# One block of alignment and experts: borders and constants of the first stage set elsewhere, and another order between path and experts

## The edit

In the first stage, the lane constants that VectorE computed in one block after the fifth group are computed in two blocks, after the third and the fourth; the border of the distance ring is written by ScalarE (`wave_border`) and no longer by VectorE; four cost steps instead of two stand ahead of the last group's squares; TensorE does four more idle matmuls (2 and 2) near the start. Between path and experts, ScalarE lays the second sequence's path cells right after the walk (`cells_second`: per half and kind of row, three activations over 1024 columns) and VectorE no longer does it later; `gated` of the second sequence moves ahead of its first alignments; two more buffers take centred tokens; the last six `centred` of the first sequence stand ahead of the last squares; the matmuls of `invert(0)` that don't need the pads are done ahead of them; TensorE does 10 and 14 matmuls without use (`fill`); the store of the second token group moves from GpSimd's queue to SyncE's, behind the stores of centred tokens; shares and choices change their order.

```diff
+        def home(t):
+            return t % (NX + 2) if t < TB else t % NX
...
+            sp.dma_start(out_v[1], x[:, GT:2 * GT, :]).then_inc(s_out[1], 16)
...
-            tokens_out(1)
...
+            for i in range(NG - 1):
                 squares_by_token(i)
                 if i + 2 < NG:
                     stats(i + 2)
-            dedge = flat[:, dlo:dlo + DR * CS * W1].rearrange("p (n w) -> p n w", w=W1)[:, :, 0]
-            v.wait_ge(s_tr, CH * NG)
-            link(v.memset(dedge, 0.0))
-            link(v.tensor_scalar(dedge, dedge, edge, None, ALU.add))
+                if i == 2:
+                    lane_classes()
+                if i == 3:
+                    lane_columns()
+
+            v.wait_ge(s_edge, 1)
...
-            for s in range(0, 2):
+            for s in range(0, EARLY):          # EARLY = 4
                 step(s)
             squares_by_token(NG - 1, (0, 1))
-            step(2)
+            step(EARLY)
             squares_by_token(NG - 1, (2, 3))
...
+            v.scalar_tensor_tensor(spans[:, 0, :, :], limits[:, :, 0, :, 1], -1.0, limits[:, :, 1, :, 1],
+                                   ALU.mult, ALU.subtract).then_inc(s_span, 1)
+            v.tensor_tensor(spans[:, 1, :, :], limits[:, :, 0, :, 1], limits[:, :, 1, :, 1], ALU.subtract).then_inc(s_span, 1)
...
-            cells(1, 0, lambda: (ids(0), scales(0)))
-            cells(1, 1)
-            lay_shares(0)
-            choose(1, lambda: shares_by_tile(0))
+            ids(0)
+            choose(1, lambda: (scales(0), lay_shares(0)))
+            shares_by_tile(0)
...
+            def wave_border():
+
+                act.wait_ge(s_tr, CH * NG)
+                dedge = flat[:, dlo:dlo + DR * CS * W1].rearrange("p (n w) -> p n w", w=W1)[:, :, 0]
+                nc.scalar.activation(dedge, counting[:, 0:DR * CS], ACT.Identity, scale=0.0,
+                                     bias=edge).then_inc(s_edge, 1)
...
                 if i == NG - 1:
                     roots(i)
+                    wave_border()
...
+            def cells_second():
+
+                act.wait_ge(s_span, 2)
+                act.wait_ge(s_one, 1)
+                act.wait_ge(s_late, 7)
+                n = 0
+                for half in range(2):
+                    for k, rows in enumerate((pmain, prest)):
+                        if n:
+                            act.wait_ge(s_pa, n)
+                        nc.scalar.activation(offspan, ticks[:, :], ACT.Abs, scale=2.0,
+                                             bias=spans[:, 0, half, k:k + 1]).then_inc(s_off, 1)
+                        act.wait_ge(s_off, 2 * n + 1)
+                        nc.scalar.activation(offspan, offspan, ACT.Relu, bias=spans[:, 1, half, k:k + 1]).then_inc(s_off, 1)
+                        act.wait_ge(s_off, 2 * n + 2)
+                        nc.scalar.activation(rows[:, 1, half * HT:(half + 1) * HT], offspan, ACT.Relu, scale=-1.0,
+                                             bias=onecol[:, 0:1]).then_inc(s_pa, 1)
+                        n += 1
+
+            cells_second()
...
-            for t in range(10, TB, 2):
+            for t in range(10, TB):
                 centred(t)
-                centred(t + 1)
-                if t < TB - 2:
-                    squares(10 + (t - 10) // 2)
-            for t in range(12, TB):
+            for t in range(10, TB):
                 squares(t)
             root(0)
+            nc.scalar.activation(gates[:, 0:1], eps[:, :], ACT.Exp)
+            shares(0)
             members_turned(0)
-            shares(0)
...
+            act.wait_ge(s_out[1], 16)
             copy_in(0)
...
             gate()
+            for _ in range(WARM // 4):
+                nc.tensor.matmul(psum[:, 3, 0:P], ident[:, :], ident[:, :], start=True, stop=True)
             for n in range(B):
                 context(n)
+            for _ in range(WARM // 4):
+                nc.tensor.matmul(psum[:, 3, 0:P], ident[:, :], ident[:, :], start=True, stop=True)
...
+            def fill(n):
+                pe.wait_ge(s_x1, 12)
+                for _ in range(n):
+                    nc.tensor.matmul(psum[:, 3, :], pmain[:, 0, 0:P], sm[:, 0, 0, 0:C], start=True, stop=True)
+
             def invert(b):
 
-                pe.wait_ge(s_oneh, b + 1)
+                pe.wait_ge(s_numl, b + 1)
+                if b:
+                    pe.wait_ge(s_oneh, b + 1)
                 sets = sets_of(b)
                 for i in range(KT):
...
+                if b == 0:
+                    fill(10)
+                    pe.wait_ge(s_oneh, 1)
+                for e in range(LAST):
+                    ins = nc.tensor.matmul(psum[:, 7, 0:JT], padhot[:, e, :], padset[:, e, :],
+                                           start=False, stop=(e == LAST - 1))
                 ins.then_inc(s_inv, 1)
...
             invert(0)
-            for t in range(TB, TB + TB // 2):
+            for t in range(TB, NT):
                 gated(t)
...
             align(16)
             align(17)
-            for t in range(TB + TB // 2, NT):
-                gated(t)
+            fill(14)
             turn(0)
```

More of the change, by code:

```diff
@@ L157, in flamingo_block @@
         HT = T // 2
+        spans = sb("row_spans", [P, 2, 2, 2])
         ticks = sb("ticks", [P, HT], F16)
@@ L176, in flamingo_block @@
         eps = sb("eps", [P, 1])
+        onecol = sb("one_column", [P, 1])
         gates = sb("gates", [P, 2])
@@ L185, in flamingo_block, with stored, normal @@
         x2 = stagef[:, :].rearrange("p (n c) -> p n c", c=C)
+        def home(t):
+            return t % (NX + 2) if t < TB else t % NX
+        def stored(t):
+            return sum(home(u) == home(t) for u in range(t + 1))
+        def normal(t):
+            return x2[:, home(t), :] if home(t) < NX else work[:, home(t) - NX, :]
         st6 = sb("st6", [P, NT, 6])
@@ L193, in flamingo_block @@
         tmpq = work[:, 2, 0:3 * NS].rearrange("p (k s) -> p k s", k=3)
+        offspan = work[:, 0:2, :].rearrange("p k c -> p (k c)")
         held = work[:, 2:4, :].rearrange("p k c -> p (k c)").bitcast(F16).rearrange("p (k c) -> p k c", k=2)
@@ L296, in flamingo_block @@
         s_eps = sem("eps_set")
+        s_one = sem("one_set")
         s_edge = sem("wave_border_set")
@@ L348, in flamingo_block @@
         s_p = sem("path_cells")
+        s_pa = sem("path_cells_second")
+        s_span = sem("row_spans")
+        s_off = sem("ticks_off_span")
         s_lim = sem("row_limits")
@@ L368, in flamingo_block @@
         s_oneh = sem("slots_one_hot")
+        s_numl = sem("slot_numbers_laid")
         s_inv = sem("slots_inverted")
@@ L374, in flamingo_block @@
         s_scale = sem("tile_shares")
-        s_x2 = [sem(f"x2_stored{h}") for h in range(NX)]
+        s_x2 = [sem(f"x2_stored{h}") for h in range(NX + 2)]
         s_xi = [sem(f"tile_gathered{h}") for h in range(UX)]
@@ L414, in flamingo_block @@
         CONSTS = 14
-        AHEADS = 5
         WARM = 10
@@ L419, in flamingo_block @@
         CG_AT = 0
+        EARLY = 4
         RING = (4, 5, 0, 1, 2, 3)
@@ L426, in flamingo_block @@
         COUNTS = (7, 6)
+        RANKS = ((6, 3 * G * TB), (7, 2 * P))
         def bank(t):
@@ L495, in x2_out @@
                 sp.wait_ge(s_xn2, t + 1)
-                sp.dma_start(x2_d[b][(t % TB) * P:(t % TB + 1) * P, :], x2[:, t % NX, :]).then_inc(s_x2[t % NX], 16)
+                sp.dma_start(x2_d[b][(t % TB) * P:(t % TB + 1) * P, :], normal(t)).then_inc(s_x2[home(t)], 16)
             for t in range(TB):
                 x2_out(t)
+            sp.dma_start(out_v[1], x[:, GT:2 * GT, :]).then_inc(s_out[1], 16)
             sp.wait_ge(s_xi[1], 16)
@@ L635, in gather @@
                     pool.wait_ge(s_ids, b + 1)
[L636 to L639, removed]
+                    for t in range((b + 1) * TB - (NX if b else NX + 2), (b + 1) * TB):
+                        pool.wait_ge(s_x2[home(t)], 16 * stored(t))
+                    pool.wait_ge(s_out[0], 16)
                     pool.wait_ge(s_sq, UX)
@@ L688, in _ @@
             v.memset(eps[:, :], EPS).then_inc(s_eps, 1)
+            v.memset(onecol[:, :], 1.0).then_inc(s_one, 1)
             def borders():
@@ L782, in _, with lane_classes, lane_columns @@
                 stats(i)
-            for i in range(AHEADS):
+            def lane_classes():
+                v.wait_ge(s_const, CONSTS)
+                v.tensor_copy(columns[:, :], counting[:, 1:W1])
+                link(v.tensor_scalar(third[:, :], thirds[:, :], 0.0, None, ALU.is_ge))
+                link(v.tensor_reduce(cls, third[:, :], AX.X, ALU.add))
+                link(v.scalar_tensor_tensor(cls, cls, -3.0, thirds[:, 0:1], ALU.mult, ALU.add))
+                link(v.tensor_scalar(cls, cls, 3.0, None, ALU.add))
+                link(v.tensor_scalar(leave, cls, 2.0, None, ALU.is_equal))
+                link(v.tensor_tensor(size, cls, leave, ALU.add))
+                link(v.tensor_scalar(size, size, 1.0, 0.5, ALU.add, ALU.mult))
```

(49 more changed lines are left out.)

## The computation

```python
def align(small, large):                   # 154 context rows, 2048 normalised tokens
    D = sqrt(max(|a|^2 + |b|^2 - 2 a @ b.T, 0))
    R = dtw_cost(D)                        # R[i,j] = D[i,j] + min(R[i-1,j], R[i,j-1], R[i-1,j-1])
    path = backtrack(R)                    # from the last cell to the first
    return zeros_like(large).at[path.j].add(small[path.i])

x = x + tanh(g_xattn) * vmap(align)(ctx, layernorm(x))
h = layernorm(x)
w, sel = top_k(h @ gate_w.T, 2); w = softmax(w)
x = x + tanh(g_ffn) * sum_e w_full[:, e] * (h @ expert_w[e].T)
```

## Where the time went without the edit

| | |
|---|---|
| median of 3 runs | 621.41 us (620.58 to 621.87) |
| profiled execution, its own time | 620.15 us |
| its span | 618.3 us |
| TensorE matmuls busy | 470.4 us (76%) |
| VectorE busy | 285.5 us (46%) |
| ScalarE busy | 241.6 us (39%) |
| GpSimd busy | 237.3 us (38%) |
| chain that ended last: PE, DVE, DMA, issue | 55%, 31%, 6%, 4% |

### Profiler output for the unedited kernel

The page is one execution under the profiler, slowest core; times in us unless marked ns, Lnnn a source line. Parts: engine busy times, 40 slices in busy tenths (PEclk is TensorE's granted clock), DMA queues, the critical chain, the costliest instruction groups (busy, mean ns, idle before and its releaser), DMA issues.

```text
span 618.3 us, 7831 instructions
## 1 busy us (share of the span) xinstructions
PE 470.4 (76%) x2124; PEld 277.6 (45%) x2124; DVE 285.5 (46%) x1523; ACT 241.6 (39%) x446; POOL 237.3 (38%) x226
## 2 busy tenths in 40 slices
PE   7999585667000001848999999999999999999994
PEld 6999564434000001325455544444444444444441
DVE  6768899999988885999951400000000000000000
ACT  4557774545300000583778332222222222222221
POOL 5550230000000000004443456668666865766643
PEclk8999988767555555877999999999999999999998
DMA  8964368510060003466978857787778876877864
GB/s 292 344 214 137 88 180 241 154 27 2 0 256 16 1 1 142 167 242 222 282 188 265 268 104 138 138 165 139 123 142 160 143 138 128 152 138 137 146 103 57
DMA packets 56438, 92.41 MB, mean 149 GB/s; under 512 B 19285, under 2 KB 19285, under 8 KB 56237
## 3 DMA queue, kind: packets, MB, share of 16 engines
q0 software_dynamic: 18016, 43.00, 36.5%
q1 hardware_dynamic: 33853, 40.51, 19.8%
q10 hardware_dynamic: 4528, 8.41, 4.0%
HBM read 50.68 MB, written 41.21 MB: 149 GB/s over the span
## 4 chain that ended last, share of the span: by engine, by line
PE 55%; DVE 31%; DMA 6%; issue 4%; ACT 3%; ACTq 0%; SPq 0%; POOL 0%; POOLq 0%; DVEq 0%
PE psum L1693 41%; PE psum L1678 5%; DVE met L925 5%; DVE waves L839 4%; DVE tokens L928 3%; DVE tokens L863 3%; PE psum L1468 2%; DMA dist_rows<-work 2%; DVE shf L830 2%; DVE tokens L842 2%; DVE tokens L987 2%; PE psum L1620 2%; DVE tokens L833 2%; DMA tokens<-in_x_dram 1%; DMA tokens<-x_rows,gather_ids 1%
## 5 line engine op out<-in xcount | busy, mean ns | idle before, releaser
L1693 PE MATMUL psum<-big,tokens 128*128 x624 | 280.7, 593 | 0.0
L1693 PEld LDWEIGHTS psum<-big,tokens 128*128 128x128 f32 x624 | 112.6, 190 | 112.7 <-issue 112.7
L643 POOL DMA_INDIRECT tokens<-x_rows,gather_ids x78 | 79.1, 1014 | 45.3 <-DVE add_ids L1129 14.3
L656 POOL DMA_INDIRECT out_dram<-work,add_ids x40 | 63.2, 1580 | 54.4 <-DMA out_dram<-work,add_ids 23.2
L656 POOL DMA_INDIRECT out_dram<-prow,add_ids x38 | 59.9, 1577 | 45.3 <-DMA out_dram<-prow,add_ids 11.0
L663 POOL DMA_DIRECT2D out_dram<-tokens x2 | 1.8, 910 | 171.6 <-DVE tokens L987 171.6
L1402 ACT ACTIVATE work<-psum,tile_shares 128x512 f32<-128x512 f32 x40 | 27.5, 686 | 99.1 <-PE psum L1693 93.5
L1402 ACT ACTIVATE prow<-psum,tile_shares 128x512 f32<-128x512 f32 x38 | 26.0, 686 | 92.1 <-PE psum L1693 92.1
L1363 ACT ACTIVATE stage<-tokens,nm 128x512 f32<-128x512 f32 x32 | 21.6, 713 | 98.3 <-DVE tokens L987 98.2
L1678 PEld LDWEIGHTS psum<-ident,tokens 128*128 128x128 f32 x312 | 39.3, 143 | 38.6 <-issue 35.9
L1589 PE MATMUL psum<-side,work 128*128 128x2 f32 x8 | 1.9, 356 | 70.7 <-DVE work L946 70.7
(11 more groups left out here) (315 smaller groups left out, 617.9 us busy)
## 6 DMA issues: line engine op xcount, KB each, us to landing
tokens<-in_x_dram SPq DMA_DIRECT2D x16, 1024.0 KB, 10.7
stage<-in_L_ffn_expert_w_dram ACTq DMA_DIRECT2D x8, 1024.0 KB, 6.0
x_rows<-stage SPq DMA_DIRECT2D x32, 256.0 KB, 2.4
out_dram<-tokens SPq DMA_DIRECT2D x6, 1024.0 KB, 7.8
tokens<-dist_rows SPq DMA_DIRECT2D x52, 64.0 KB, 2.2
dist_rows<-work SPq DMA_DIRECT2D x16, 160.0 KB, 2.0
out_dram<-tokens POOLq DMA_DIRECT2D x2, 1024.0 KB, 5.1
dist_rows<-prow SPq DMA_DIRECT2D x5, 256.0 KB, 9.4
```

The costliest lines, as they stand in the source:

```text
L643: pool.indirect_dma_start(out=xin[:, n % UX, :], out_offset=None, in_=x2_d[b][:, :], in_offset=bass.IndirectOffsetOnAxis(ap=gids[:, b, j:j ...
L656: pool.indirect_dma_start(out=out_d.rearrange("b t c -> (b t) c"), in_=yout(n), in_offset=None, out_offset=bass.IndirectOffsetOnAxis(ap=ai ...
L1693: ins = nc.tensor.matmul(psum[:, UP + n % UP, :], xinT[:, n % UX, c, :], expT[:, bass.ds(own, 1), c, :].rearrange("p o d -> p (o d)"), sta ...
```

## Expected

The prediction took the chain of waits as the bound, with TensorE running the 78 expert tiles without a gap. 1.9 us (first stage) plus 2.2 us (between path and experts) made 4.1 us, so 617.3 us, range 614.0 to 620.6.

## On the chip

Run time stayed within half a per cent, down by 0.31%.

The changed kernel takes 620.27 us (median of 20 runs, 616.79 to 622.52); the kernel before takes 621.35 us (20 runs, 619.77 to 623.84). The two medians lie 1.1 us apart; the ratio on record for these runs, by which this document goes, is 0.9969 with a 95% interval of 0.9955 to 0.9983: faster by 0.31%, about 1.9 us (1.1 to 2.8 us), where 4.1 us were forecast. The profiled execution after took 619.70 us, its span is 617.8 us, 0.5 us less than before. Times inside a kernel are read from one profiled execution each.

A forecast was written before the change was run, and what follows sets the result against it.

The forecast's parts named there:

- a tile that starts earlier ends the kernel earlier by as much: Expert tiles: TensorE does all 78 without a gap, so an earlier tile start shortens the kernel by the same amount.
- the sum: Whole kernel: 1.9 us from the first stage plus 2.2 us between path and experts, 4.1 us, so 617.3 us.
- First stage: 1.9 us forecast: 50 to 66 us: of 4.25 us for constants, 1.9 us return, as TensorE's 116 matmuls take 14.1 us at the earlier pace.
- That the constants cost nothing in earlier groups: First stage: VectorE is idle 4.65 of 16 us in earlier groups, so the moved constants should cost nothing; TensorE becomes the limit.
- Between path and experts: 2.2 us forecast: Walk to experts: first gather about 2 us earlier, first turn about 1.5 us earlier with a faster clock; 2.2 us counted.
- The pieces: Between path and experts: twelve ScalarE activations at 1.2 us each, first gather about 2 us earlier, last stores hardly holding it.
- The other side, 623.5 us: Between path and experts: centred tiles 4 us late, gather waits for the last store, idle matmuls at half clock; slower 0.06.

## Looking back

### Why the prediction was right about the direction and wrong about the size

**The outcome and its cause.** The kernel is about 1.9 us faster because its expert tiles begin earlier: the second tile's matmuls start at 289.78 us instead of 293.01 us in the profiled runs. It is not 4.1 us faster for two reasons. The lead is smaller than forecast: over eight profiled runs the two changed places are worth about 0.9 and 1.5 us on the mean, 2.4 us together. And TensorE then meets a wait that moves along only in part: the transposes of the 12th tile, the first of the second sequence, stand in its order ahead of the 11th tile's matmuls and need a gather that is late. In the profiled runs the lead was 3.24 us at the 10th tile and 0.34 us at the last. With nothing changed but the order of those two on TensorE, the new kernel took 617.5 us, 0.9944 (0.9924 to 0.9964) of the time before instead of 0.9969 (0.9955 to 0.9983); with four stores held back until that gather had landed it took 617.58 us, 0.9942 (0.9923 to 0.9960). Two edits that have only that wait in common give the same 1.6 us, though their intervals overlap that of the change a little.

**The step that failed: "a tile that starts earlier ends the kernel earlier by as much".** The prediction took it that the 78 expert tiles run without a gap. In the profile before there was a gap of 1.01 us at the 12th tile, and the sum made no use of it. An engine that waits 1 us for a transfer has reached the transfer's own time already; what brings the engine there earlier lengthens the wait by as much as the transfer does not move along. Here the wait grew by 1.26 us, to 2.27 us, and the clock fell with it: behind the idle time the granted clock was 0.50, the lower level of 1.2 GHz, from 342.4 to 345 us, where the kernel before had 1.00 behind its wait, and the transposes and matmuls behind the wait took 5.88 us instead of 4.26 us (durations as the timeline gives them). Of the lead of 3.24 us that is 1.26 us for the wait and 1.62 us for the clock.

**How far the gather moved along.** It was issued 2.6 us earlier than before (334.15 against 336.74 us) and took 8.27 us instead of 7.65 us, so it landed 2.0 us earlier, while TensorE came to it 3.2 us earlier. It was slow in both kernels: four stores of 1 MB had gone out on another queue ahead of it, by 4.4 us in the new kernel and by 3.9 us in the old, and the DMA engines were fully taken (share 1.04 and 1.03 of the stretch from 336 to 345 us). With the stores held back it took at most 4.05 us. The Trainium skill says on its page "DMA: Bandwidth & Descriptors", section "Issuing engines are not separate DMA queues", that transfers of all issuing engines run on the same 16 DMA engines and interleave; the traces here agree: behind stores issued by SyncE a gather issued by GpSimd took twice the time that it took without them.

**What the two changed places were worth.** The two kernels and six variants of them were profiled once each; the variants have one part of the change alone, or an edit against the wait, or both. Over these eight runs:

| stretch | without that part of the change | with it | difference of the means |
|---|---|---|---|
| start to the first cost step that needs the last distances | 76.67 to 77.92 us (4 runs) | 75.17 to 77.37 us (4 runs) | 0.9 us |
| matmuls that turn the walk's stops into limits, to the second tile's matmuls | 52.63 to 53.02 us (3 runs) | 51.10 to 51.75 us (5 runs) | 1.5 us |

From the 10th tile's matmuls to the 32 matmuls behind the 11th tile, where the wait stands, it took 8.53 us in the kernel before, 11.38 us in the kernel after, 11.37 us with the first stage's part alone and 9.39 us with the order between path and experts alone. In the four runs with the 12th tile's transposes put behind the 11th tile's matmuls or the stores held back it took 8.34 to 8.49 us.

**First stage: 1.9 us forecast, about 0.9 us measured.** The kernel before with this part alone took 620.19 us against 620.71 us, a ratio of 0.9986 (0.9971 to 1.0002), with a wait of 2.14 us at the 12th tile in it; the table has 0.9 us for this part ahead of that wait. This term is the second step that failed, mis-sized from the start: it counted the 116 matmuls of the stretch from 50 to 66 us at the pace of an earlier one, 132 in 16 us, but TensorE was busy for 14.94 of these 16 us, so 1.06 us was all that could be closed there, and the full stretch now holds 127. Nor is the hole in every run of the old first stage: in the kernel before with the 12th tile's transposes put behind the 11th tile's matmuls the same stretch holds 126 matmuls, without a gap. That the constants cost nothing in earlier groups, and that TensorE is then the limit in that stretch, holds.

What the sum left out has two sides. The four further idle matmuls, for which nothing was counted, came with a granted clock of 1.00 from 10 to 20 us, where it was 0.83; the first 16 transposes took 1.75 us instead of 3.53 us and the first products started at 14.21 us instead of 16.18 us, 1.97 us earlier. And that lead was given back by another transfer. The chain of waits of the kernel after shows it (start us, us, what):

```profile
28.02 10.62 DMA dist_rows<-work
...
38.73 0.68 ACT work L1251
39.41 0.02 issue
39.43 0.63 ACT work L1260
40.06 1.92 ACT big L1241 x4
...
42.52 0.21 DVE inverse_roots L765
...
43.78 4.65 PE psum L1514 x32
```

A store of distances, issued at 28.02 us, lands at 38.64 us among transfers that keep the DMA engines full (share 1.02 from 20 to 36 us). ScalarE waits for it, then copies the transposed tokens late, and TensorE's products of that group start at 43.78 us. VectorE follows ScalarE in this chain, so the constants that it now computes in these groups don't cause the delay. In the kernel before the same store was issued at 29.99 us and landed at 37.74 us; with the first stage's part alone it was issued at 27.78 us and landed at 37.48 us. So TensorE gained 1.97 us at the start and 1.06 us at the hole that closed, and lost 1.68 us idle from 36 to 50 us: 1.35 us in sum, and the first cost step that needs the last distances came 1.33 us earlier (75.89 instead of 77.22 us). The lead of this pair is thus in part luck: it owes more to the idle matmuls, to which the sum gave nothing, than to the hole, from which the sum expected all. That the late store causes the idle stretch is read from traces and no run was made for it; in the changed kernel with the four stores held back, where the first products started late, at 17.64 us, TensorE had no gap from 36 to 66 us.

**Between path and experts: 2.2 us forecast, 1.9 us by the trace of this pair, 1.5 us on the mean of the eight runs.** Counted from the matmuls that turn the walk's stops into limits (239.99 us before, 238.68 us after), the second tile's matmuls start after 51.10 us instead of 53.02 us. The pieces held: the twelve activations by which ScalarE lays the second sequence's path cells took 1.15 us each against the 1.2 us estimated, and the first gather left 2.1 us earlier. ScalarE's first centring came 2.1 us late, but with the last six centrings ahead of the squares the last centred tile of the first sequence went out by 273.0 us instead of 275.2 us. With this part alone, the kernel took 620.27 us against 620.75 us, 0.9985 (0.9969 to 1.0001), with the wait at the 12th tile 1.85 us long. The two parts alone make 0.9986 x 0.9985 = 0.9971, the change as a whole 0.9969: they add up, and each has the wait in it.

**The other side, 623.5 us, did not come.** It took ScalarE to be 4 us late with every centred tile, so that the last store holds the first gather, and the 14 idle matmuls to run at half clock. ScalarE was late by 2.1 us at the first tile and had caught up at the last; the 14 idle matmuls ran in 3.19 us at nearly full clock (0.97 from 273 to 290 us).

**What stays open.** How the 2.2 us that are missing divide between the smaller lead and the wait. With the 12th tile's transposes put behind the 11th tile's matmuls in both kernels, the change is worth 2.7 us (617.5 against 620.22 us): 1.4 us less than forecast is then the lead, and some 0.8 us the wait. But the kernel before gained about 0.9 us from that edit (0.9986, 0.9968 to 1.0003), of which its trace shows only 0.2 us, as a wait of 0.88 us for the shares took the place of the wait for the gather. And the order between path and experts with that edit gave 620.02 us, 0.9981 (0.9965 to 0.9997), 0.25 us less than without it, though the stretch with the wait is 0.9 us shorter in its trace; runs of one kernel lie up to 5.7 us apart, and intervals of 1 us to either side don't settle it.

### What to carry to other kernels

Before a lead at one stage is added to the end, look down the bounding engine's order for the next place where it waits for a transfer, however short that wait is: it is the place where the lead is given back. Ask of that transfer whether its issue moves along, and what large transfers share the DMA engines with it. Where the wait stands in an engine's own order, put work that is ready ahead of it, or let the large transfers that nobody needs yet go behind it; then look which wait comes next, here 0.94 us for the shares. What a hole is worth is read from the idle time in it and not from a count of matmuls of different kinds. And read a lead of 1 or 2 us from several executions: here the same first stage varied by 1.3 to 2.2 us from one to the next.

### What the runs showed of the hardware

- A gather of one tile took 7.65 to 8.27 us in four profiled runs where four 1 MB stores of another queue had gone out ahead of it, and at most 4.05 us where they were held back.
- In the kernel after TensorE's granted clock fell around a wait of 2.27 us to 0.50, the lower level of 1.2 GHz (from 342.4 to 345 us; matmuls of the next tile 4.77 us instead of 3.60 us), and so it did around a wait of 2.14 us with the first stage's part alone (0.50 from 345 to 347 us; 5.29 us); behind waits of 1.01 us in the kernel before and 1.85 us with the order between path and experts alone the matmuls stayed at 3.60 us.
- With four further idle matmuls near the start the first 16 transposes took 1.75 us in three of four profiled runs, and without them 3.40 to 3.53 us in all four. In the fourth run with them, the one with the stores held back, TensorE still idled 1.87 us there, and the transposes took 3.41 us.
- The granted clock of a stretch and the durations in it can differ: in both profiled runs with the old first stage and the 12th tile's transposes put behind the 11th tile's matmuls the clock shows 1.00 from 10 to 20 us, and these transposes took 3.41 us there too.
